# Expert tiles turned by VectorE in 32x32 blocks instead of by TensorE

### Which function is being tuned?

```python
gate_logits = jnp.einsum('bnd,de->bne', x, gate_w)            # 3200 tokens, D = 128, E = 8
top_k_probs, top_k_idx = jax.lax.top_k(softmax(gate_logits), 2)
top_k_weights = top_k_probs / jnp.sum(top_k_probs, axis=-1, keepdims=True)
comb = jnp.sum(one_hot(top_k_idx, E) * top_k_weights[..., None], axis=2)
h = jax.nn.gelu(jnp.einsum('bnd,edf->benf', x, w1))           # F = 512
expert_out = jnp.einsum('benf,efd->bend', h, w2)
output = jnp.einsum('bne,bend->bnd', comb, expert_out)
```

### Which lines change?

VectorE's transpose turns each 32x32 block by itself. The load therefore puts the blocks where they belong: the tile's 128 token rows are read in pieces of 32 values (128 bytes), with the group of 32 columns deciding the partition block. The two columns behind the tokens come in a second transfer, their rows in the order that the blocks give. Turned tiles go straight to their place in SBUF; TensorE's turn and ScalarE's copy are gone. POOL's sends are written out one by one, without a loop and without the extra semaphore step ahead of each.

```diff
 
         values = v_ones[0].rearrange("p t n w -> p (t n w)")
         tile_in = [values[:, n * ROW:(n + 1) * ROW] for n in range(NB)]
+        tile_tokens = [rows_in[:, TOKEN:D] for rows_in in tile_in]
         tile_out = [ctx_nat[1][:, n, :] for n in range(NB)]
         tile_home = [sb(f"tile_home{n}", [P, 1], U32) for n in range(NB)]
         w1_tile = ctxT[:, 0:2 * F].rearrange("p (n f) -> p n f", n=2)
...
         scratch = ps("scratch", [P, 2, 512])
         hidden_in = [scores[:, n, :] for n in range(2)]
         y_in = [scores[:, 2 + n, 0:D] for n in range(2)]
-        turned_in = [scores[:, 4, 0:P], scratch[:, 0, 0:P]]
-
-
         x_loaded = [sem(f"x_loaded{h}") for h in range(3)]
         w_loaded = sem("w_loaded")
         mask_loaded = sem("mask_loaded")
...
                 if not isinstance(t, int) or t >= NB:
                     sp.wait_ge(y_ready, t - NB + 1)
                 row = sp.value_load(table[0:1, 1, bass.ds(t, 1)], min_val=0, max_val=E * CAP)
-                sp.dma_start(tile_in[n], expert_rows[bass.ds(row, P), :]).then_inc(tile_loaded[n], 16)
+                rows_of = expert_rows[bass.ds(row, P), :]
+                sp.dma_start(tile_tokens[n].rearrange("p (t d) -> p t d", d=Q),
+                             rows_of[:, TOKEN:D].rearrange("(i t) (g d) -> g i t d", i=Q, d=Q)).then_inc(tile_loaded[n], 16)
+                sp.dma_start(tile_in[n][:, HOME:ROW], rows_of[:, HOME:ROW].rearrange("(i t) c -> t i c", i=Q)).then_inc(tile_loaded[n], 16)
 
             for t in range(NB):
                 load_tile(t, t)
...
 
             def send(t, n):
                 pool.wait_ge(y_ready, t + 1)
-                carry_wait(pool, pool_passed)
                 nc.gpsimd.indirect_dma_start(
                     out=outputs[:, :], out_offset=bass.IndirectOffsetOnAxis(ap=tile_home[n][:], axis=0),
                     in_=tile_out[n], in_offset=None, bounds_check=TOP * B * SQ - 1, oob_is_err=False
                 ).then_inc(y_sent[n], 16)
 
-            with pool.Fori(0, NT // NB) as i:
-                for n in range(NB):
-                    send(NB * i + n, n)
-            send(NT - 1, 0)
+            for t in range(NT):
+                send(t, t % NB)
             add_outputs(pool, nc.gpsimd, YB - YPOOL, YB, y_step_pool, out_ready_pool)
 
 
...
             pe.wait_ge(table_ready, 2)
             pe.wait_ge(w_experts_loaded, 16 * (1 + E))
 
-            def turn_tile(t, n, i):
-                pe.wait_ge(tile_loaded[n], 16 * (i + 1))
-                if not isinstance(t, int) or t >= 2:
-                    pe.wait_ge(tileT_ready, t - 1)
-                nc.tensor.transpose(turned_in[n % 2], tile_in[n][:, TOKEN:D], ident[:]
-                                    ).then_inc(tile_turned, 1)
-
             def up(t, n):
 
                 pe.wait_ge(tileT_ready, t + 1)
...
                                             start=(c == 0), stop=(c == FC - 1))
                 last.then_inc(y_in_psum, 1)
 
-            turn_tile(0, 0, 0)
-
             def tile(t, n, i):
 
-                if not (isinstance(t, int) and t == NT - 1):
-                    turn_tile(t + 1, (n + 1) % NB, i + (n + 1) // NB)
                 up(t, n)
                 if not (isinstance(t, int) and t == 0):
                     down(t - 1, (n - 1) % NB)
...
             nc.scalar.activation(warm[:], gate_diff[:], ACT.Gelu_apprx_tanh)
 
 
-            def take_tile(t, n):
-                act.wait_ge(tile_turned, t + 1)
-                if not isinstance(t, int) or t >= 2:
-                    act.wait_ge(hidden_in_psum, t - 1)
-                nc.scalar.copy(tileT[:, n % 2, :], turned_in[n % 2]).then_inc(tileT_ready, 1)
-
             def gelu(t, n):
                 act.wait_ge(hidden_in_psum, t + 1)
                 if not isinstance(t, int) or t >= 2:
...
                 nc.scalar.activation(hiddenT[:, n % 2, :, :], hidden_in[n % 2].rearrange("p (c r) -> p c r", c=FC),
                                      ACT.Gelu_apprx_tanh).then_inc(hidden_ready, 1)
 
-            take_tile(0, 0)
-
             def tile(t, n):
-                if not (isinstance(t, int) and t == NT - 1):
-                    take_tile(t + 1, n + 1)
                 gelu(t, n)
 
             for n in range(NB):
...
                 nc.vector.tensor_copy(w1_tile[:, n % 2, :], w1_sb[:, bass.ds(expert, 1), :].rearrange("p o f -> p (o f)")
                                       ).then_inc(w1_ready, 1)
 
+            def turn_tile(t, n, i):
+
+                dve.wait_ge(tile_loaded[n], 32 * (i + 1))
+                if not isinstance(t, int) or t >= 2:
+                    dve.wait_ge(hidden_in_psum, t - 1)
+                nc.vector.transpose(tileT[:, n % 2, :], tile_tokens[n]).then_inc(tileT_ready, 1)
+
             def take_home(t, n, i):
 
-                dve.wait_ge(tile_loaded[n], 16 * (i + 1))
                 if not isinstance(t, int) or t >= NB:
                     dve.wait_ge(y_sent[n], 16 * i)
                 nc.vector.tensor_copy(tile_home[n][:], tile_in[n][:, HOME:HOME + 1]).then_inc(home_ready, 1)
...
                                         None, ALU.mult).then_inc(y_ready, 1)
 
             place_w1(0, 0)
+            turn_tile(0, 0, 0)
 
             def tile(t, n, i):
                 if not (isinstance(t, int) and t == NT - 1):
                     place_w1(t + 1, n + 1)
+                    turn_tile(t + 1, (n + 1) % NB, i + (n + 1) // NB)
                 take_home(t, n, i)
                 if not (isinstance(t, int) and t == 0):
                     weigh(t - 1, (n - 1) % NB)
```

More of the change, by code:

```diff
@@ L387, in xattn_moe @@
         table_ready = sem("table_ready")
-        tile_turned = sem("tile_turned")
         tileT_ready = sem("tileT_ready")
```

### Where does the old version spend its time?

One profiled execution on the slowest core, in us unless ns is written; L12 is line 12 of the kernel. 1 busy time (PEld: TensorE's weight loads), 2 busy tenths in 40 slices (PEclk: granted clock), 3 DMA queues, 4 the chain that ended last, 5 costly groups with the idle time before them and its releaser, 6 DMA issues.

```text
span 1038.4 us, 31357 instructions
## 1 busy us (share of the span) xinstructions
PE 952.1 (92%) x9962; PEld 692.2 (67%) x9963; DVE 808.4 (78%) x2143; ACT 713.8 (69%) x938; POOL 340.9 (33%) x422
## 2 busy tenths in 40 slices
PE   4399999999999999999999999999999997499980
PEld 3256666767676666666666666666666674499980
DVE  4368898989898989898988888888888986344433
ACT  1278777877778787777777777777878875244430
POOL 3191222222322232222222222322222233245454
PEclk9599999999999999999999999999999999699995
DMA  7555666666666666666666666666666664122216
GB/s 169 131 139 166 179 198 186 193 189 191 188 191 185 194 189 192 186 188 186 187 186 187 187 187 186 188 186 186 186 186 187 184 198 122 36 70 64 68 43 189
DMA packets 318042, 172.70 MB, mean 166 GB/s; under 512 B 211042, under 2 KB 266250, under 8 KB 318010
## 3 DMA queue, kind: packets, MB, share of 16 engines
q1 hardware_dynamic: 131642, 141.38, 41.8%
q10 hardware_dynamic: 181472, 24.29, 14.8%
q0 software_dynamic: 4896, 6.63, 2.1%
HBM read 36.83 MB, written 22.08 MB: 57 GB/s over the span
## 4 chain that ended last, share of the span: by engine, by line
PE 88%; POOL 3%; DMA 3%; ACTq 2%; SPq 2%; issue 1%; DVE 1%; ACT 0%; POOLq 0%; DVEq 0%
PE scores L774 32%; PE o_sum L786 27%; PE scratch L720 8%; PE scratch L711 7%; PE scores L889 5%; PE scores L900 5%; ACTq L974 1%; POOL w_sb L633 1%; SPq L568 1%; DMA x_all<-in_x_dram 1%; PE scratch L752 1%; DMA probs<-in_L_xattn_W_o_dram 1%; PE scratch L768 1%; DMA q_and_ctx<-expert_outputs 0%; POOL rows L654 0%
## 5 line engine op out<-in xcount | busy, mean ns | idle before, releaser
L1008 ACT ACTIVATE probs<-scores 128x800 f32<-128x800 f32 (+1 forms) x640 | 602.7, 973 | 151.1 <-PE scores L774 135.6
L774 PE MATMUL scores<-q_stack,k_stack 128*128 128x400 f32 x1536 | 412.1, 385 | 25.4 <-DMA q_stack<-q_rep 20.4
L1165 DVE TENSOR_SCALAR probs<-probs 128x800 f32<-128x800 f32 (+1 forms) x640 | 402.5, 662 | 12.1 <-ACT probs L1008 8.2
L774 PEld LDWEIGHTS scores<-q_stack,k_stack 128*128 128x128 f32 x1536 | 250.3, 190 | 151.0 <-ACT probs L1008 82.6
L786 PE MATMUL o_sum<-probs,v_both 128*17 128x200 f32 x6144 | 303.4, 334 | 0.0
L786 PEld LDWEIGHTS o_sum<-probs,v_both 128*17 128x17 f32 x6144 | 158.4, 97 | 109.7 <-issue 39.9
L665 POOL DMA_INDIRECT expert_rows<-rows,row_atu x64 | 72.1, 1126 | 320.1 <-DVE row_atu L1252 290.2
L720 PE MATMUL scratch<-w_turned,ctxT 128*128 128x128 f32 x768 | 101.1, 275 | 0.0
L720 PEld LDWEIGHTS scratch<-w_turned,ctxT 128*128 128x128 f32 x768 | 99.7, 191 | 0.9 <-ACT v_both L990 0.6
L711 PE MATMUL scratch<-ctxT,w_turned 128*128 128x512 f32 x186 | 85.1, 566 | 0.0
L1103 DVE COPY v_both<-scratch 128x512 f32<-128x512 f32 x93 | 63.9, 687 | 23.2 <-PE scratch L720 23.2
(11 more groups left out here) (140 smaller groups left out, 663.2 us busy)
## 6 DMA issues: line engine op xcount, KB each, us to landing
k_stack<-k_hi SPq DMA_DIRECT2D x192, 256.0 KB, 3.6
k_stack<-k_lo SPq DMA_DIRECT2D x192, 256.0 KB, 4.8
expert_rows<-fill SPq DMA_DIRECT2D x32, 406.2 KB
ctx_nat<-in_ctx_dram ACTq DMA_DIRECT2D x16, 720.0 KB
q_and_ctx<-in_ctx_dram ACTq DMA_DIRECT2D x15, 720.0 KB
q_rep<-q_parts SPq DMA_DIRECT2D x124, 50.0 KB
q_stack<-q_rep SPq DMA_DIRECT2D x124, 50.0 KB, 2.6
v_both<-expert_rows SPq DMA_DIRECT2D x57, 65.0 KB, 1.8
```

The source lines that it names most:

```text
L774: last = nc.tensor.matmul(score_banks(c)[:, m, :], k_stack[p][:, g, t * P:(t + 1) * P], q_stack[p][:, :, g, :], start=True, stop=True)
L1008: nc.scalar.activation(probs_of(c), score_banks(c), ACT.Exp, scale=SCALE).then_inc(exp_ready, 1)
L1165: nc.vector.tensor_scalar(chunk, chunk, LOW, HIGH, ALU.max, ALU.min).then_inc(probs_ready, 1)
```

### How fast was the old version?

| | |
|---|---|
| median of 3 runs | 1048.25 us (1045.24 to 1049.66) |
| profiled execution, its own time | 1040.12 us |
| its span | 1038.4 us |
| mean granted TensorE clock in it | 0.965 |
| busy: PE, DVE, ACT, POOL | 92%, 78%, 69%, 33% |
| expert stage, first `up` to the last send | about 898 to 1011 us |
| PE / DVE / ACT / POOL busy in 928 to 938 us | 10.00 / 4.20 / 4.31 / 4.85 us |
| granted clock and DMA share there | 1.00, 0.24 |
| queue q10 over the span (key and value input, in pieces of 128 bytes) | 181472 packets, 14.8% of 16 engines' span |

### What happened to the run time?

Change in run time: +6.0%.

| | before | after |
|---|---|---|
| median, both timed on the same chips (10 runs each) | 1045.75 us (1039.31 to 1052.83) | 1106.71 us (1102.78 to 1117.75) |
| ratio after / before | | 1.0596, 95% interval 1.0549 to 1.0642 |
| profiled execution: own time, span | 1040.12, 1038.4 us | 1104.06, 1102.3 us |
| mean granted TensorE clock | 0.965 | 0.964 |
| first to last weighing (56 steps of a tile) | 902.7 to 1009.2 = 106.5 us | 904.9 to 1073.9 = 169.0 us |

The kernel is 6% slower. The expert stage alone grew by 169.0 - 106.5 = 62.5 us, which is all of it (the medians differ by 61.0 us). The stage begins at about the same time (first load at 895.1 before, 894.1 after). Where a ratio has an interval it goes by runs within 1.5% of the fastest of their kernel, which leaves out one of the ten of the kernel with the VectorE turn and the old load (1058.56 us).

What follows compares the result with a forecast made beforehand. The prediction took TensorE to bound the expert stage, with VectorE's loop about as long: 1048.25 - 6.3 (turn removed) + 1.1 (given back) = 1043.0 us, stated as 1043.5 us, range 1039 to 1052.

Steps and rivals of the forecast that it cites:

- TensorE sets the pace, and the turn costs it 0.11 us a tile: Expert stage, 57 tiles: TensorE takes 1.90 us a tile without a gap, and the turn holds it 0.11 us of that.
- the 6.3 us that were to come off TensorE: Expert stage: removing TensorE's turn was to save 0.11 us on each of 57 tiles, 6.3 us in all.
- The forecast pitch of 1.79 us: Expert stage: the time a tile that TensorE alone would need without the turn, instead of 1.90 us.
- the 4.75 us forecast: Whole kernel: the forecast fall in time, from 1048.25 us to the stated 1043.5 us.
- VectorE's loop of 1.7 to 1.8 us just fits: Expert stage: weighing, copy and transpose make 1.60 us, with signals and waits 1.7 to 1.8, about TensorE's 1.79 us.
- The give-back: Expert stage: part of the saving lost again to VectorE's loop, about 0.02 us a tile, 1.1 us in all.
- The first tile loses and gains about nothing: Start of the expert stage: a TensorE turn and a ScalarE copy go, a second transfer comes; net about nothing.
- The unrolled sends bring at most tenths: POOL's sends in the expert stage: POOL has slack until its last send, so unrolling brings at most some tenths.
- SyncE as the way to end slower: Expert-stage loads: a second transfer might double 1.01 us, giving 2.03 us a tile, about 1055.7 us; slower overall had chance 0.16.
- The 512 pieces weigh little: 0.4 us a tile of the DMA engines: Expert-stage token load: pieces of 128 bytes at 13.5 ns an engine cost 0.4 us a tile over 16 engines.

### Why was the prediction wrong?

**The main cause, stated outright.** The time is set by SyncE's issue of the tile loads. One plain load in whole rows cost it 1.11 us a tile, below the 1.90 us of TensorE. The two loads of the change cost it 3.0 us, and the tile went from 1.90 to 3.02 us, which makes 62.5 us over the 56 steps of the stage. With the two new loads put into the old kernel and nothing else changed, a tile took 3.01 us and the kernel 1112.9 us; with the VectorE turn alone and the old load it took 1.89 us and 1041.96 us, 0.9958 (0.9922 to 0.9993) of before.

**TensorE sets the pace, and the turn costs it 0.11 us a tile.** True for the kernel before. But an engine that sets the pace only does so until another is slower, and the 6.3 us that were to come off TensorE did not appear. With the VectorE turn and the old load, the stage shrank by 106.5 - 105.6 = 0.9 us, not 6.3. The forecast pitch of 1.79 us came out in the first six steps; in the 50 behind them it was 1.90 us again. The whole time fell by 4.0 us there, which is close to the 4.75 us forecast, but by luck: the interval reaches from 0.7 to 8.2 us, and the stage, the only part that the change touches, shows 0.9.

**VectorE's loop of 1.7 to 1.8 us just fits.** The mechanism was right: with the old load the turned tile was ready 1.49 us after the weighing began (942.46 to 943.95), and TensorE went on 0.06 us later. The give-back was mis-sized: forecast 0.02 us a tile, measured 1.89 - 1.79 = 0.10 us. A loop that "just fits" has no room for a tile that is late: in 25 of 55 tiles TensorE's weight load followed the turned tile by 0.05 us, where it had lain ready for 1.3 us before, and in about one tile of eight VectorE's copy starts 1.2 us after the weighing instead of 0.85. How much of the 0.10 us comes from TensorE itself was not separated. The 311 ns of a block transpose held to the digit (300 to 311 ns). The Trainium skill, page "VectorE: DVE Perf Modes", section "The three transpose paths", gives the same 311 ns, there for bf16 values and here measured on fp32, and says that it turns 32x32 blocks only. The restriction is what forced the permuted load, and there the price was paid.

**The first tile loses and gains about nothing.** From the first load's issue to the first product it was 898.49 - 895.10 = 3.39 us before and 898.32 - 894.12 = 4.20 us after, so 0.8 us was lost.

**The unrolled sends bring at most tenths.** Nothing speaks against it: a send begins 1.11 us after the start of its weighing (928.78 to 929.89), where it was 1.21 us (925.50 to 926.71), and before, POOL waited 56.0 us for VectorE in 905 to 1000 us. It was not tried alone. The loss was there with the loop kept.

**SyncE as the way to end slower.** This was the step that failed. The rival was named and rightly placed, but left out of the sum, and its price was a guess: that two loads cost at most twice one, 2.03 us a tile and 1055.7 us. It was reached from the 1.01 us of a plain load, as if a transfer's issue depended on the number of transfers alone. The 1.01 was misread, too: 8.11 us from the first issue's start to the eighth's end hold seven steps and one issue of 0.34 us, so a step is 1.11 us, and twice that would have been 2.22 us a tile and some 1066 us. The runs showed otherwise. A second plain load added 0.50 us, less than assumed. The permuted order added far more: 0.61 us instead of 0.34 for the tokens, 0.94 instead of 0.33 for home and weight, 0.60 instead of 0.27 for the table read behind them. These three add 0.27 + 0.61 + 0.33 = 1.21 us to the 1.61 us of two plain loads, which makes 2.8 of the measured 3.0 us. A part of this price stood in the trace of before. There ScalarE loads the keys' input in the same order, `"(i t) (g d) -> g i t d"`, and its issue took 0.55 us at the median, where that of the plain tile load took 0.34:

```profile
L928 ACTq DMA_DIRECT2D q_and_ctx<-in_ctx_dram x15: 554/555/2925, 41.1 to 773.1; - x15
```

**The 512 pieces weigh little: 0.4 us a tile of the DMA engines.** About right. SyncE's transfers took 16.1% of the 16 engines over 900 to 1060 us with 52 tiles loaded, 0.161 x 160 / 52 = 0.50 us a tile, where before it was 0.144 x 105 / 52 = 0.29 us. It answered the wrong question: what a transfer costs the engines is not what it costs the queue that issues it.

### What carries over to other kernels?

A transfer has two prices, one in the DMA engines and one on the queue that issues it, and the second depends on the order of the access pattern and falls in part on whatever that queue does next. When a change reshapes a load in a loop, add up the issuing queue's own cycle (index read, each issue, the registers between) for the new shape, from a row that has that shape (another engine's load in the same kernel may have it), and compare it with the pitch before the gain elsewhere is counted. Deep buffering hides a load's latency, but not an issuer that is slower than the loop: eight buffers did not help here. A second transfer was affordable (1.61 us of SyncE in a pitch of 1.90), the permuted order was not. And work taken off the engine that sets the pace is gained only as far as the engine that takes it over has room: here the turned tile came only 0.05 us ahead of its use.

### What did the runs show of the hardware?

- The length of an issue followed the order, not the number of pieces: 128 pieces of 8 bytes took 0.33 us in natural order and 0.62 us permuted, 512 permuted pieces of 128 bytes took 0.61 us, and on ScalarE's queue 720 KB in the same order, 5760 such pieces, took 0.55 us. That it is the added dimension of the pattern was not tried by itself.
- The next instruction on the queue pays too. Behind a plain transfer a 4 byte read of the table took 0.27 us and a plain transfer 0.33 us; behind a permuted one they took 0.57 to 0.61 us and 0.88 us at the median. Behind a plain transfer that itself followed a permuted one the table read took 0.44 us. What in the queue holds them up is open, and so is whether issuing the second transfer from another engine would avoid it, which was not tried.
- Taking an instruction of 0.11 us out of TensorE's stream returned only 0.9 us over 56 steps, where 56 x 0.11 = 6.2 us had gone: all of it in the first six steps (1.79 us for 1.90), next to none once VectorE's turned tile came 0.05 us ahead of its use.
